# A kernel's ramp in another order: first normalisation first, constant rows by DMA, batch 1 beside batch 0

**Profile.** How to read it: one execution, slowest core, us unless ns; L and a number is a source line. 1 busy time by engine, 2 the same in 40 slices (tenths; PEclk the granted TensorE clock), 3 DMA queues, 4 the chain that set the end, 5 groups by cost and what they waited for, 6 DMA issues and landing times.

```text
span 639.3 us, 15315 instructions
## 1 busy us (share of the span) xinstructions
PE 551.3 (86%) x5395; PEld 452.6 (71%) x5395; DVE 418.5 (65%) x1185; ACT 349.9 (55%) x594; POOL 352.8 (55%) x512
## 2 busy tenths in 40 slices
PE   7736999998999988989978774868999999799996
PEld 6525678776777767667756653757888888589995
DVE  3455666688798797797799664773546565156664
ACT  4423676775675656666645453206888888433331
POOL 6213354555786767768755858522104676666551
PEclk9978999999999999999999887878999999899999
DMA  4789888678977887887766269758999999766653
GB/s 153 221 220 335 250 255 255 192 219 240 283 221 239 275 252 196 253 267 206 243 202 194 72 174 295 224 167 294 355 359 414 392 411 414 254 194 193 204 179 121
DMA packets 105907, 158.02 MB, mean 247 GB/s; under 512 B 12426, under 2 KB 76010, under 8 KB 105706
## 3 DMA queue, kind: packets, MB, share of 16 engines
q1 hardware_dynamic: 93978, 130.50, 64.8%
q0 software_dynamic: 9216, 25.18, 12.0%
q10 hardware_dynamic: 2640, 1.40, 0.7%
HBM read 84.20 MB, written 71.30 MB: 243 GB/s over the span
## 4 chain that ended last, share of the span: by engine, by line
PE 43%; DVE 20%; POOL 9%; issue 9%; DMA 8%; SPq 5%; ACT 5%; DVEq 0%; POOLq 0%; ACTq 0%
DVE mneg L1253 6%; PE banks L860 5%; PE banks L849 5%; PE banks L921 5%; PE banks L875 4%; PE banks L942 4%; POOL xs_dram L1640 3%; DMA xb<-xs_dram 3%; PE banks L542 3%; PE banks L711 2%; DMA xs_dram<-zero 2%; PE banks L910 2%; POOL rs L1622 2%; PE banks L576 2%; SPq L357 2%
## 5 line engine op out<-in xcount | busy, mean ns | idle before, releaser
L1253 DVE TENSOR_REDUCE mneg<-banks 128x6 f32<-128x768 f32 x128 | 121.4, 951 | 37.2 <-PE banks L551 36.3
L1652 POOL TENSOR_SCALAR_AFFINE_SELECT pt<-pt 128x512 f32<-128x512 f32 x128 | 81.6, 641 | 90.4 <-ACT pt L975 84.2
L975 ACT ACTIVATE pt<-banks 128x768 f32<-128x768 f32 x128 | 103.4, 812 | 50.3 <-PE banks L577 46.6
L1640 POOL DMA_INDIRECT xs_dram<-xn2s,place x96 | 96.2, 1002 | 50.5 <-PE banks L849 14.1
L549 PE MATMUL banks<-k,q 96*128 96x128 bf16 x256 | 51.8, 225 | 30.0 <-DVE mneg L1253 28.7
L592 PE MATMUL banks<-pt,vp 128*32 128x256 f32 (+1 forms) x1024 | 56.3, 339 | 14.6 <-POOL pt L1652 14.6
L576 PE MATMUL banks<-q,k 98*128 98x256 bf16 x256 | 57.1, 276 | 3.5 <-ACT pt L975 1.6
L549 PEld LDWEIGHTS banks<-k,q 96*128 96x128 bf16 x256 | 26.0, 102 | 43.1 <-DVE mneg L1253 28.9
L592 PEld LDWEIGHTS banks<-pt,vp 128*32 128x32 f32 x1024 | 27.1, 110 | 38.7 <-POOL pt L1652 16.3
L1724 POOL DMA_INDIRECT q_all<-ys_dram,place x32 | 30.7, 959 | 38.8 <-DMA ys_dram<-yb 27.1
L550 PE MATMUL banks<-k,q 124*128 124x128 bf16 x256 | 51.2, 223 | 0.0
(11 more groups left out here) (173 smaller groups left out, 1395.6 us busy)
## 6 DMA issues: line engine op xcount, KB each, us to landing
ys_dram<-yb SPq DMA_DIRECT2D x36, 512.0 KB, 8.1
xb<-xs_dram SPq DMA_DIRECT2D x35, 512.0 KB, 8.2
xs_dram<-zero SPq DMA_DIRECT2D x45, 256.0 KB, 4.4
xs_dram<-zero SPq DMA_DIRECT2D x18, 384.0 KB, 5.2
parts_dram<-kp SPq DMA_DIRECT2D x16, 384.0 KB
k<-parts_dram SPq DMA_DIRECT2D x32, 192.0 KB, 3.4
parts_dram<-qp SPq DMA_DIRECT2D x16, 384.0 KB
q<-parts_dram SPq DMA_DIRECT2D x32, 192.0 KB, 3.5
```

The costliest lines, as they stand in the source:

```text
L975: nc.scalar.activation(pt[:, 2 * p:2 * p + 2, 0:S + P], st_banks(b, p)[:, :, 0:S + P], ACT.Exp, scale=SC / QS).then_inc(exp_sb, 1)
L1253: nc.vector.tensor_reduce(mneg[b % 2][:, 2 * j:2 * j + 2, :], two[:, :, 0:S + P].rearrange("p e (i k) -> p e i k", k=P), axis=AX.X, op=ALU ...
L1640: gp.indirect_dma_start(xs_dram[tree], bass.IndirectOffsetOnAxis(ap=place[:, k:k + 1], axis=0), xn2s[m % RING][:, t, :], None).then_inc(sc ...
L1652: pool.affine_select(out=diag, in_=diag, compare_op=ALU.is_ge, fill=0.0, base=0, pattern=[[0, 2 * T], [1, P]], channel_multiplier=-1).then ...
```

**Old kernel.**

| what | value |
|---|---|
| time, median of 3 runs | 641.17 us (640.68 to 641.4) |
| profiled execution, its own time | 641.38 us |
| its span in the profile | 639.3 us |
| PE busy | 551.3 us (86%) |
| DVE busy | 418.5 us (65%) |
| ACT busy | 349.9 us (55%) |
| POOL busy | 352.8 us (55%) |
| DMA, mean over the span | 247 GB/s |

**Reference program.**

```python
x = x + xattn(layernorm(x), ctx, ctx, w_q, w_k, w_v, w_o)    # 16 heads, causal, scale 1/sqrt(16)
h = layernorm(x)
q, k, v = (fff(h, *tree) for tree in ("q", "k", "v"))        # 4 tests choose 1 of 16 leaves, 64 hidden, relu
x = x + softmax(q @ k.T / 16) @ v

def fff(h, node_w, node_b, w1, b1, w2, b2):
    cur = 0
    for _ in range(4):
        cur = 2 * cur + 1 + (h . node_w[cur] + node_b[cur] >= 0)
    leaf = cur - 15
    return relu(h @ w1[leaf] + b1[leaf]) @ w2[leaf] + b2[leaf]
```

**Patch.**

- GpSimd makes the factors of q after the first `rsqrt`, not before it.
- The constant rows of buffer 0 were written by two wide casts (32x4096, ScalarE and VectorE) and copied to buffers 1 and 2 by DMA. Now a bfloat16 tile of 128x128 is widened to 512 columns, and DMAs fill all three buffers of `q4` and `k4` from it.
- The projections and splits of batch 1 stand beside those of batch 0, in another order, on all engines; the q projection of batch 1 goes to another PSUM bank; the fillers of TensorE (`warm`) stand elsewhere.
- SyncE: another order of unloads and stacks; x of batches 3 and 4 is loaded earlier; the zeroing of pages (-2, -1) goes from the ramp to steps 1 and 2; the load of the output biases goes from step 4 to step 0.
- The split of the output biases on VectorE goes from steps 8 to 10 to steps 1 to 3.

```diff
@@ -62,6 +62,7 @@
 NPLACE = 20
 PIECES = 4
 FIRST = 8
+WIDTH = 4 * P
 U = 4
 UP = 8
 KB = 9
@@ -151,8 +152,8 @@
         mneg = [at(f"mneg{i}", [P, NH, 3]) for i in range(2)]
         mlast = [at(f"mlast{i}", [P, NH]) for i in range(2)]
         m_hi, m_lo = at("m_hi", [P, S], BF), at("m_lo", [P, S], BF)
-        kw, qw = at("kw", [P, P]), at("qw", [P, P])
-        kf, qf = kw[KS:P, :], qw[KS:P, :]
+        kw, qw = at("kw", [P, P], BF), at("qw", [P, P], BF)
+        kw4, qw4 = at("kw4", [P, WIDTH], BF), at("qw4", [P, WIDTH], BF)
         nd = [at(f"nd{i}", [P, C * S]) for i in range(HQ)]
         rden = [at(f"rden{i}", [P, T * C * 4]) for i in range(HQ)]
         arow = at("arow", [P, T, D])
@@ -375,22 +376,28 @@
                 sp.dma_start(wl0[:, ls, 0:W2], leafw1[0, :, ls, :]).then_inc(wt_late[0], 16)
                 for half in (0, HID):
                     sp.dma_start(wl0[half:half + HID, ls, W2:WROW], leafw2[0, 0:HID, ls, :]).then_inc(wt_late[0], 16)
-                if k == 0:
-
-                    sp.wait_ge(alloc_const, 12)
-                    for row in range(0, P, 32):
-                        sp.dma_start(b2raw[row:row + LEAVES, :, :],
-                                     leafw2[:, HID, :, 0:D].rearrange("t l d -> l t d")).then_inc(b2_in, 16)
+            def load_b2():
+
+                sp.wait_ge(alloc_const, 12)
+                for row in range(0, P, 32):
+                    sp.dma_start(b2raw[row:row + LEAVES, :, :],
+                                 leafw2[:, HID, :, 0:D].rearrange("t l d -> l t d")).then_inc(b2_in, 16)
 
             def step(b, n, u):
                 if b == NB - 1:
 
                     sp.wait_ge(ml_sb, b + 1)
                     sp.dma_start(q4[b % BUFS][KS + 1:KM, :, :], m_lo[0:NH, :]).then_inc(m_row, 16)
-                if has(b, 4):
+                if has(b, 4) and b > 0:
                     load_x(b + 4)
+                if b == 0:
+                    sp.wait_ge(consts, NCONST)
                 if b <= NB:
                     zero_pages(b)
+                if b in (1, 2):
+                    zero_pages(b - 3)
+                if b == 0:
+                    load_b2()
                 if b == NB + 1:
                     zero_after(b + 1)
                 if has(b, -1):
@@ -423,42 +430,45 @@
                     if b == NB:
                         zero_after(b + 1)
 
-            def const_copy(z):
-
-                sp.wait_ge(const_rows[0], 2)
-                for full in (q4, k4):
-                    sp.dma_start(full[z][KS:P, :, :], full[0][KS:P, :, :]).then_inc(const_rows[z], 16)
+            def const_fill(z, full, wide):
+
+                sp.dma_start(full[z][KS:P, :, :].rearrange("p h k -> p (h k)").rearrange("p (n w) -> p n w", w=WIDTH),
+                             wide[KS:P, :].unsqueeze(1).to_broadcast([P - KS, NH * S // WIDTH, WIDTH])
+                             ).then_inc(const_rows[z], 16)
 
             def ramp():
                 for b in range(2):
                     load_x(b)
                     load_c(b)
-
-                unload(0, 1)
+                sp.wait_ge(k_factor, WIDE + 3)
+                const_fill(0, k4, kw4)
                 load_x(2)
                 load_c(2)
+                unload(0, 1)
+                sp.wait_ge(q_factor, WIDE + 2)
+                const_fill(0, q4, qw4)
                 sp.wait_ge(unloaded[0], 16)
-                for c in range(C):
-                    stack(0, c, ms=(1,))
+                stack(0, 0, ms=(1,))
+                unload(1, 1)
 
                 unload(0, 0)
+                load_x(3)
+                stack(0, 1, ms=(1,))
                 sp.wait_ge(unloaded[0], UNLOADS)
-                for c in range(C):
-                    stack(0, c, ms=(0,))
-                unload(1, 1)
+                stack(0, 0, ms=(0,))
                 unload(1, 0)
-                for z in range(1, BUFS):
-                    const_copy(z)
-                load_x(3)
+                stack(0, 1, ms=(0,))
+                const_fill(1, k4, kw4)
+                const_fill(1, q4, qw4)
+                load_c(3)
                 sp.wait_ge(unloaded[1], UNLOADS)
                 for c in range(C):
                     stack(1, c)
+                load_x(4)
+                const_fill(2, k4, kw4)
+                const_fill(2, q4, qw4)
                 unload(2, 1)
                 unload(2, 0)
-                load_c(3)
-                sp.wait_ge(consts, NCONST)
-                for b in (-2, -1):
-                    zero_pages(b)
 
             ramp()
             pipeline(step)
@@ -555,7 +565,7 @@
                 if j % 4 == 0:
                     pe.wait_ge(stacked[j // 4][b % BUFS], landed(b, j // 4))
                 if j == 0 and b < BUFS:
-                    pe.wait_ge(const_rows[b], 32 if b else 2)
+                    pe.wait_ge(const_rows[b], 32)
 
             def scores(b, n, u, j):
 
@@ -781,37 +791,36 @@
                 pe.wait_ge(c_in[0], 16)
                 pe.wait_ge(wk_in, 16)
                 project(W_BANKS[0], wk, lambda c: ct[0][:, c, :]).then_inc(k_ps, 1)
-                warm(FILL_K)
+                warm(FILL)
                 pe.wait_ge(ident_ok, 3)
                 transpose_in(0)
-                warm(FILL_X)
+                pe.wait_ge(c_in[1], 16)
+                project(W_BANKS[1], wk, lambda c: ct[1][:, c, :]).then_inc(k_ps, 1)
                 pe.wait_ge(xnT_sb, 1)
                 pe.wait_ge(wq_in, 16)
                 project(G7, wq, lambda c: xnT[:, c * S:c * S + S]).then_inc(q_ps, 1)
-                pe.wait_ge(c_in[1], 16)
-                project(W_BANKS[1], wk, lambda c: ct[1][:, c, :]).then_inc(k_ps, 1)
                 transpose_in(1)
-                warm(FILL)
+                warm(FILL_X)
 
                 pe.wait_ge(xnT_sb, 2)
+                pe.wait_ge(k1_sb, 1)
+                pe.wait_ge(kr_sb, 1)
+                project(W_BANKS[0], wq, lambda c: xnT[:, c * S:c * S + S]).then_inc(q_ps, 1)
+                pe.wait_ge(weights, 16 * 5)
                 pe.wait_ge(q1_sb, 1)
                 pe.wait_ge(qr_sb, 1)
-                project(G7, wq, lambda c: xnT[:, c * S:c * S + S]).then_inc(q_ps, 1)
-                warm(FILL)
-                pe.wait_ge(weights, 16 * 5)
-                pe.wait_ge(q1_sb, 2)
-                pe.wait_ge(qr_sb, 2)
                 for t in range(T):
                     for c in range(C):
                         last = mm(G7[:, t * D:t * D + D], ct[0][:, c, t * P:t * P + P], wv[:, c, :],
                                   start=(c == 0), stop=(c == C - 1))
                 last.then_inc(v_ps, 1)
+                warm(FILL_K)
                 for j in range(PAIRS):
                     first_scores(j)
                     if j == 1:
                         pe.wait_ge(c_in[2], 16)
-                        pe.wait_ge(k1_sb, 1)
-                        pe.wait_ge(kr_sb, 1)
+                        pe.wait_ge(q1_sb, 2)
+                        pe.wait_ge(qr_sb, 2)
                         project(W_BANKS[0], wk, lambda c: ct[2][:, c, :]).then_inc(k_ps, 1)
                     if j == 2:
                         transpose_in(2)
@@ -1086,27 +1095,22 @@
                 ge(act, q_ps, b)
                 nc.scalar.copy(xnT[:], G6[:]).then_inc(xnT_sb, 1)
 
-            def q_parts(b):
-                first_part(qp, Q1, G7, q_ps, b, q1_sb, QS)
-                second_part(qp, Q2, q_rem, qr_sb, b, q2_sb)
-
-            def k_parts(b, ps):
-                first_part(kp, K1, ps, k_ps, b, k1_sb, 1.0)
-                second_part(kp, K2, k_rem, kr_sb, b, k2_sb)
-
             def ramp():
                 act.wait_ge(k_factor, WIDE + 2)
-                nc.scalar.copy(k4[0][KS:P, :, :].rearrange("p h (i k) -> p (h i) k", k=P),
-                               kf.unsqueeze(1).to_broadcast([P - KS, NH * T, P])).then_inc(const_rows[0], 1)
+                nc.scalar.copy(kw4[:].rearrange("p (n k) -> p n k", k=P),
+                               kw[:].unsqueeze(1).to_broadcast([P, WIDTH // P, P])).then_inc(k_factor, 1)
                 norm_out(0)
                 first_part(kp, K1, W_BANKS[0], k_ps, 0, k1_sb, 1.0)
                 copy_xnT(0)
                 second_part(kp, K2, k_rem, kr_sb, 0, k2_sb)
-                q_parts(0)
+                first_part(kp, K1, W_BANKS[1], k_ps, 1, k1_sb, 1.0)
                 norm_out(1)
-                k_parts(1, W_BANKS[1])
+                second_part(kp, K2, k_rem, kr_sb, 1, k2_sb)
+                first_part(qp, Q1, G7, q_ps, 0, q1_sb, QS)
                 copy_xnT(1)
-                q_parts(1)
+                second_part(qp, Q2, q_rem, qr_sb, 0, q2_sb)
+                first_part(qp, Q1, W_BANKS[0], q_ps, 1, q1_sb, QS)
+                second_part(qp, Q2, q_rem, qr_sb, 1, q2_sb)
                 act.wait_ge(consts, 2)
                 act.wait_ge(v_ps, 1)
                 nc.scalar.copy(vp[0][:].rearrange("p t h c -> p (t h) c")[:, :, 0:DK],
@@ -1195,6 +1199,7 @@
             def norm_in(b, n, s):
 
```

(30 more changed lines are left out.)

**After the run.** The kernel now needs 1.5% less time.

The kernel takes 631.38 us (median of 9 runs, 629.84 to 633.61), against 640.97 us for the kernel before (10 runs, 638.29 to 644.2). The ratio is 0.9849, with a 95% interval from 0.9826 to 0.9872: faster by 1.5%. The profiled execution took 631.96 us.

What follows compares the result with a forecast made beforehand. No one engine was taken to bind the start, a chain of small operations and DMA waits, so ramp savings reach the end nearly whole. 11.6 us by step 1, less 2, plus 0.5, about 10: 631.0 us, between 626.0 and 636.0.

Steps and rivals of the forecast that it cites:

- earlier first scores: Ramp: first unload of k near 11.2 us instead of 14.32, first scores near 25.5 instead of 28.44, 3 us gained.
- wait for x of batch 3 gone: Ramp, among the maxima of batch 0: VectorE's 4.62 us wait goes because x comes long before; 7.6 us together.
- slow clock lies earlier: Before TensorE's first scores: a longer gap moves the slow stretch, seen from 40 to 50 us, earlier; about even.
- step 0, from its third maximum on: Step 0: six zeroing DMAs, holding SyncE's queue 5.68 us ahead of the stacks of batch 2, move away; 4 us gained.
- steps 1 to 3: Steps 1 and 2: six zeroing DMAs each instead of three, with DMA engines fully busy earlier; 2 us taken off.
- bias split out of steps 8 to 10: Full steps 8 to 10: taking the bias split out of them gives 0.5 us.

**Why the prediction was right.**

The forecast was 631.0 us, a gain of 10 us: 3 from an earlier first normalisation, 4.6 from a vanished wait for x of batch 3, 4 from zeroing DMAs moved out of step 0, less 2 for their traffic in steps 1 and 2, plus 0.5 from moving the bias split. The kernel took 631.38 us against 640.97, a gain of 9.6. **The main cause is the ramp and step 0: by the last maximum of batch 1 the kernel is 8.86 us ahead.** The first scores come 2.61 us earlier, and two waits of VectorE for late loads of x, 4.62 us and 2.24 us, are gone. Moving the bias split added 1.6 us more by batch 11, and about the same was lost in steps 13 and 14, mostly to TensorE's clock. The total was right in part by luck. Where the forecast had 11.6 us by the start of step 1 there were 8.86, and where it had 1.5 us lost behind that, the lead of the profiled executions ended at 9.1. In the forecast's own terms (us of lead, worked out from the milestones and the rows):

| term | forecast | measured |
|---|---|---|
| earlier first scores | 3 | 2.6 |
| wait for x of batch 3 gone | 4.6 | 4.8 |
| slow clock lies earlier | 0 | -2.2 (ramp 1.65, step 0 0.5) |
| step 0, from its third maximum on | 4, as zeroing | 3.6, as a wait for x of batch 4 |
| steps 1 to 3 | -2, as DMA traffic | -2.4, as the bias split |
| bias split out of steps 8 to 10 | 0.5 | 4.0 |
| steps 13 and 14 | not in it | -1.6 |
| second phase | not in it | 0.3 |

**The earlier start: right, 2.61 us for 3.** The first scores begin at 25.83 us instead of 28.44. With the old beginning put back alone (q factors before the first normalisation, two wide casts) they began at 28.61, and the kernel took 634.47 us. What slowed the first normalisation is seen in the rows. It started 1.26 us later, behind the q factors, and then a GpSimd operation on 128x2 elements took 2.18 us while VectorE's cast of 32x4096 ran, ended 0.09 us behind it, and took 0.23 us when no cast ran. The two parts were not tested apart. The Trainium skill says in "SBUF — State Buffer", under "Who interferes with whom", that GpSimd shares its SBUF ports with VectorE's second pair, and that a cast in a two-port mode blocks it for the whole instruction. The traces agree with the blocking; they do not show the mode.

**The wait for x of batch 3: right, but a slow clock took 1.65 us of it back.** The path from the first scores to the last maximum of batch 0 fell from 14.26 us to 11.08, by 3.2 us. Its second part, from the maxima behind the k projection on, fell from 11.24 us to 6.41, the whole of the wait of 4.62 us and 0.2 us more. Its first part rose from 3.02 us to 4.67: TensorE now stands 6.17 us before its first scores, where it had stood 1.04, and behind this gap the first scores take 1.25 us instead of 0.69 and the k projection 3.04 us instead of 1.94, with VectorE idle for 2.00 us meanwhile. In step 0 the q projection takes 3.40 us instead of 2.85. The prediction said that the slow stretch would lie earlier and come out about even; this is the step of it that failed, by 2.2 us, and the size is partly chance, since the k projection took from 2.79 to 3.73 us in the runs. The reason given for the vanished wait, that x is loaded earlier in the order, was also too simple. With this load back at its old place in SyncE's order, and its statistics among the maxima, no wait came back, and these maxima took the same 6.41 us. The load had been late because SyncE's queue reached it late, at 33.67 us, behind 4.3 us of copies of constant rows; that these copies were the delay is argued from the rows.

**Step 0: 3.07 us for 4, by another mechanism.** Here the prediction misread a row. It took the maximum at 65.01 us for the first of batch 2, and reasoned that the zeroing DMAs delayed the stacks of batch 2. That row is the seventh maximum of batch 1, and the stacks of batch 2 were not yet needed: with the six zeroing DMAs put back before step 0 the step took 21.68 us, no more than the 21.80 of the changed kernel, and the time was 631.62. What had held step 0 was x of batch 4, queued behind the zeroing. VectorE stood 2.24 us for it, TensorE then 3.52 us, and the value projection behind this gap took 3.44 us instead of 1.95. From its third maximum on the step took 15.11 us then and 11.51 now, and the slower q projection at its start took 0.5 us of that back. With x of batch 4 put behind nine zeroing DMAs VectorE stood 4.46 us, this part of the step took 16.84 us, the whole step 27.32 us, and the kernel 638.26 us. With x behind six of them, as before the change, the wait was only 0.42 us and cost nothing (11.52 us), so how much this order costs depends on when VectorE asks; the 3.6 us are explained by the rows of the kernel before, not reproduced to the tenth.

**The loss in steps 1 to 3: right in size, wrong in cause.** Forecast were 2 us, from the DMA traffic of the zeroing moved into steps 1 and 2; measured 2.42, about 0.8 in each of the three steps. With the zeroing DMAs taken out of steps 1 and 2 again these steps kept their lengths (18.85 and 21.48 us against 18.86 and 21.48). With the bias split taken out of steps 1 to 3 the loss was gone: the lead stayed at 9.0 us. The split stands between the second and third maximum of a step, and pushes the third from 2.07 us behind the second to 2.80. That the mean DMA share was 1.01 in a stretch of the ramp was no measure of these steps.

**Taking the split out of steps 8 to 10: 4.0 us, not 0.5.** This is the term that was mis-sized most. The three steps became 1.39, 0.28 and 2.35 us shorter. With the split put back there, the lead fell from 9.03 us to 8.24 across them instead of rising from 6.40 to 10.42, and at the last maximum of batch 11 that kernel was 2.2 us behind the changed one. VectorE's busy share of 84% between 200 and 250 us in the kernel before already said that it has little idle time there; the split, 1.3 us of operations, cost these steps from 0.28 to 2.35 us each. The net worth of the move is 4.0 less 2.4, 1.6 us, against the kernel before, and 2.2 us by the run that put the split back.

**What the forecast did not have: 1.6 us lost in steps 13 and 14.** The lead fell from 10.42 to 8.78 us. The 0.24 us of step 13 is in every run with the change (20.08 us against 19.84); its cause is not shown. In step 14 TensorE waits 3.30 us for GpSimd in both kernels, and the clock behind that gap differs. The kernel before, its timeline and a window:

```profile
357.69 1.02 PE L592 MATMUL banks<-pt,vp 128*32 128x256 f32 x16 [3.30 <-POOL pt L1652]
```

```profile
357.00:363.00 6.00, 5.31 (x50) 4.54 (x51) 2.46 (x4) 3.92 (x7) 4.28 (x6) 0.72 0.12 44
```

The kernel after:

```profile
347.51 1.51 PE L602 MATMUL banks<-pt,vp 128*32 128x256 f32 x16 [3.29 <-POOL pt L1655]
```

```profile
347.00:353.00 6.00, 5.49 (x43) 4.40 (x44) 1.85 (x4) 3.33 (x6) 4.00 (x5) 0.50 0.12 44
```

A granted clock of 0.50 is the lower level, 1.2 GHz, for all of the six microseconds; 0.72 is a mix of both. Step 14 took 23.95 us before, 25.35 after, and from 23.30 to 25.33 us in the six runs, none of which changed anything in this step. The Trainium skill says in "TensorE: Matmul & The Clock Gate", under "HAM oscillation — how this bites in real kernels", that a gap in TensorE's work puts its clock back to the lower level, so that what follows starts slow. The rows above agree. Whether the shift of the ramp decides how much of step 14 is slow, or chance does, stays open: there is one profile of each kernel. The two that took 25.3 us are the two that reach this step earliest, at 336.70 and 337.11 us; four that reach it between 338.3 and 340.9 us took 23.3 to 23.4 us, and the two that reach it later 24.45 and 23.95 us. This also hides small effects in the times: three kernels that had lost 1.2 to 2.2 us of the lead by batch 13 got about 2 us back in step 14 of their profiles, and their medians lie within 1.2 us of the changed kernel, or below it.

**What to carry to other kernels.**

Put a milestone into the trace that every iteration passes (here the last maximum of each batch), and subtract two kernels there: it shows in which iteration each part of a change acts, when the total is a sum of gains and losses. Before giving a price to a late transfer, find the instruction that waits for it, and check by its count in the loop whose data that is; a busy queue is not a wait. When an experiment costs less or more than expected, find the row at which it falls behind: here 1.35 us looked like the price of moved statistics and lay in two projections before and behind them, slow by the clock. Filler work of 1.3 us is not free by being short: it cost 0.8 us a step where the engine had gaps of 1 us, and up to 2.4 us where the engine was busy for 84% of the time.

**What the runs showed of the hardware.**

- A GpSimd operation on 128x2 elements took 2.18 us under VectorE's cast of 32x4096 from float32 to bfloat16 (2.29 us), and 0.23 us when no cast ran; it ended 0.09 us behind the cast.
- Gaps of TensorE cost more than their length here. After 3.52 us of idle time eight matmuls of 128x256 in float32 took 3.44 us, after 6.16 us of it 3.73 us, and at the higher clock 1.95 us. After gaps of 5.8 to 6.5 us at the same place of the program they took 2.79 to 3.73 us in seven kernels. After 3.3 us in step 14 the slow stretch differed from kernel to kernel, and with it the step by up to 2 us.
